# Recurrence norms: sums of squares by one product with a block matrix of ones, in place of sums by step that are widened and transposed

## What was changed

The selector becomes a 128x128 matrix with two blocks of ones, one for each sequence, and is the stationary operand; the squares are the moving one. One product gives the sum of squares on all 64 channels of a sequence at once, 128x512. The root and the reciprocal are taken at that width, in place, and one multiplication normalises the layer's output in all three layers. The copies and transposes of the inverses are gone (the layer norm ahead of layer 0 keeps its own), and with them the columns rms_s and rms_i. As the last layer's output is normalised ahead of the product with up_w, the sum to the rows is a plain addition over 512 elements, and the router's two products accumulate in one place. The placing tables are changed throughout; only some are shown.

```diff
-UP = [[5448, 5520], [7200, 7249], [8641, 8904], [10392, 10464]]
-SPREAD = [[4082, 5139, 6720, 8257], [4608, 5664, 7392, 9096], [5136, 6432, 8160, 9720]]
-RESCALE = [[1009, 1278, 1681, 2065], [1152, 1416, 1827, 2260], [1275, 1608, 2040, 2424]]
-NORMS = [[4560, 5569, 7250, 9072], [5088, 6384, 8088, 9672], [5424, 7104, 8640, 10368]]
-INVERSE = [[1128, 1394, 1825, 2258], [1274, 1584, 2018, 2401], [1345, 1801, 2161, 2592]]
-R_PLACE = [[None, None, 72, 192], [1488, 1969, 2352, 2784]]
+SPREAD = [4082, 5256, 6818, 8232]
+RESCALE = [1009, 1320, 1705, 2043]
+UP = [[5448, 5496], [6961, 7008], [8904, 9072], [10248, 10344]]
+NORMALISE = [[1128, 1416, 1848, 2280], [1248, 1560, 2040, 2401], [1345, 1729, 2208, 2544]]
+NORMS = [[4560, 5664, 7392, 9073], [5040, 6216, 8137, 9648], [5424, 6912, 8664, 10176]]
+R_PLACE = [[None, None, 72, 192], [1489, 1873, 2352, 2688]]
...
-        half_sel = sb("half_sel", [P, NB])
+        same_seq = sb("same_seq", [P, P])
...
-        NS = TPC * NB
-        rms_s = sb("rms_s", [P, HC * NS])
-        rms_i = sb("rms_i", [P, HC * NS])
...
-                g.memset(half_sel[b * DO:(b + 1) * DO, b:b + 1], 1.0)
+                g.memset(same_seq[b * DO:(b + 1) * DO, b * DO:(b + 1) * DO], 1.0)
...
-                logits = bk[cc][1][:, 0:NJ * E]
-                if f:
-
-                    v.tensor_tensor(lgr[:, :].rearrange("p (b j e) -> p b j e", b=NB, e=E),
-                                    bk[cc][1][:, NJ * E:2 * NJ * E].rearrange("p (j b e) -> p b j e", b=NB, e=E),
-                                    rms_i[:, cc * NS:(cc + 1) * NS].rearrange("p (j b) -> p b j", b=NB)[:, :, :, None]
-                                    .to_broadcast([P, NB, TPC, E]), ALU.mult)
-                    dve.drain()
-                    v.tensor_tensor(lgr[:, :], lgr[:, :], logits, ALU.add)
-                    dve.drain()
-                    logits = lgr[:, :]
-                v.tensor_tensor(jx(lgt), logits.rearrange("p (j e) -> p j e", e=E), per_j(rs[:, 0:NJ]), ALU.mult)
+                v.tensor_tensor(jx(lgt), bk[cc][1][:, 0:NJ * E].rearrange("p (j e) -> p j e", e=E), per_j(rs[:, 0:NJ]), ALU.mult)
...
 
-            def inverse(l, c):
+            def rescale(c):
+
+                cc = c % 2
+                dve.wait_ge(r_rb[c % 2], c // HC + 1)
+                dve.wait_ge(s_seq, c + 1)
+                v.tensor_tensor(seq_b[cc][:, 3:3 + CH], r_ti_b[cc], bk[cc][0][:, :], ALU.mult).then_inc(r_xx[c % 2], 1)
+
+            def normalise(l, c):
+
                 cc = c % 2
                 dve.wait_ge(r_sr[c % 2], turn(l, c))
-                one = slice(cc * NS, (cc + 1) * NS)
-                v.reciprocal(rms_i[:, one], rms_s[:, one])
-                dve.drain()
-                if l == NL - 1:
-                    return
-                v.tensor_copy(r_a_b[cc].rearrange("p (g n) -> p g n", n=DO), rms_i[:, one, None].to_broadcast([P, NS, DO])
-                              ).then_inc(r_si[c % 2], 1)
-
-            def rescale(l, c):
-
-                cc = c % 2
-                dve.wait_ge(r_rb[c % 2], turn(l, c))
-                if l == 0:
-                    dve.wait_ge(s_seq, c + 1)
-                v.tensor_tensor(seq_b[cc][:, 3:3 + CH], r_ti_b[cc], bk[cc][0][:, :], ALU.mult).then_inc(r_xx[c % 2], 1)
+                v.reciprocal(r_x_b[cc], r_x_b[cc])
+                dve.drain()
+                if l < NL - 1:
+                    v.tensor_tensor(seq_b[cc][:, 3:3 + CH], r_ti_b[cc], r_x_b[cc], ALU.mult).then_inc(r_xx[c % 2], 1)
+                else:
+                    v.tensor_tensor(r_ti_b[cc], r_ti_b[cc], r_x_b[cc], ALU.mult).then_inc(r_n[c % 2], 1)
 
             def add_recurrence(c, hh):
-
                 cc = c % 2
                 dve.wait_ge(s_up, c * 2 + hh + 1)
-                for j in range(2):
-                    for b in range(NB):
-                        r = tile_of(c, b, 2 * hh + j, 0, D)
-                        f = cc * NS + (2 * hh + j) * NB + b
-                        last = v.scalar_tensor_tensor(out=r, in0=bk[cc][b][:, j * D:(j + 1) * D], scalar=rms_i[:, f:f + 1],
-                                                      in1=r, op0=ALU.mult, op1=ALU.add)
+                for b in range(NB):
+                    r = rows_bcj[:, b, c, 2 * hh:2 * hh + 2, 0:D]
+                    last = v.tensor_tensor(r, bk[cc][b][:, :].rearrange("p (j d) -> p j d", j=2), r, ALU.add)
                 last.then_inc(s_add, 1)
...
-                a.activation(rms_s[:, cc * NS:(cc + 1) * NS], bk[cc][1][:, 0:NS], ACT.Sqrt, scale=1.0 / DO,
-                             bias=eps_rms[:, :]).then_inc(r_sr[c % 2], 1)
+                a.activation(r_x_b[cc], bk[cc][1][:, :], ACT.Sqrt, scale=1.0 / DO, bias=eps_rms[:, :]).then_inc(r_sr[c % 2], 1)
...
-                    last = t.matmul(o[:, :, j, :], lg_t[cc][:, j * P:(j + 1) * P],
-                                    pick[:, :].rearrange("p (b e) -> p b e", b=NB), start=True, stop=True)
-                if f:
-                    for j in range(TPC):
-                        last = t.matmul(bk[cc][1][:, NJ * E + j * NB * E:NJ * E + (j + 1) * NB * E],
-                                        r_ti_b[cc][:, j * P:(j + 1) * P], up_r[:, :], start=True, stop=True)
+                    tokens = slice(j * P, (j + 1) * P)
+                    last = t.matmul(o[:, :, j, :], lg_t[cc][:, tokens], pick[:, :].rearrange("p (b e) -> p b e", b=NB),
+                                    start=True, stop=not f)
+                    if f:
+                        last = t.matmul(o[:, :, j, :], r_ti_b[cc][:, tokens], up_r[:, :].rearrange("p (b e) -> p b e", b=NB),
+                                        start=False, stop=True)
                 last.then_inc(s_ls[f], 1)
...
             def norms(l, c):
+
                 pe.wait_ge(r_yk[c % 2], turn(l, c))
-                for j in range(TPC):
-                    last = t.matmul(bk[c % 2][1][:, j * NB:(j + 1) * NB], r_x_b[c % 2][:, j * P:(j + 1) * P], half_sel[:, :],
-                                    start=True, stop=True)
-                last.then_inc(r_ss[c % 2], 1)
-
-            def spread(l, c):
-                pe.wait_ge(r_si[c % 2], turn(l, c))
-                if l == 0:
-
-                    pe.wait_ge(s_lk[LN], c + 1)
+                t.matmul(bk[c % 2][1][:, :], same_seq[:, :], r_x_b[c % 2], start=True, stop=True).then_inc(r_ss[c % 2], 1)
+
+            def spread(c):
+                pe.wait_ge(r_si[c % 2], c // HC + 1)
+
+                pe.wait_ge(s_lk[LN], c + 1)
                 for j in range(TPC):
                     last = t.transpose(bk[c % 2][0][:, j * P:(j + 1) * P], r_a_b[c % 2][:, j * P:(j + 1) * P], ident[:, :])
                 last.then_inc(r_rb[c % 2], 1)
 
             def up(c, hh):
-
-                pe.wait_ge(r_sr[c % 2], turn(NL - 1, c))
+                pe.wait_ge(r_n[c % 2], c // HC + 1)
```

More of the change, by code:

```diff
@@ L33 @@
-ADD = [[1368, 1370], [1802, 1826], [2208, 2256], [2593, 2617]]
-SPREAD = [[4082, 5139, 6720, 8257], [4608, 5664, 7392, 9096], [5136, 6432, 8160, 9720]]
-RESCALE = [[1009, 1278, 1681, 2065], [1152, 1416, 1827, 2260], [1275, 1608, 2040, 2424]]
-TAP = [[1034, 1279, 1705, 2065], [1176, 1416, 1922, 2281], [1276, 1610, 2041, 2426]]
-CONVOLVE = [[1032, 1296, 1705, 2112], [1153, 1464, 1829, 2280], [1277, 1632, 2042, 2472]]
-GATES = [[4224, 5232, 6960, 8544], [4776, 5952, 7680, 9264], [5160, 6625, 8256, 10032]]
@@ L39 @@
[L39 to L44, removed]
@@ L45 @@
-NORMS = [[4560, 5569, 7250, 9072], [5088, 6384, 8088, 9672], [5424, 7104, 8640, 10368]]
-RMS_ROOT = [[1129, 1392, 1921, 2280], [1274, 1609, 2018, 2425], [1368, 1801, 2162, 2593]]
-INVERSE = [[1128, 1394, 1825, 2258], [1274, 1584, 2018, 2401], [1345, 1801, 2161, 2592]]
[L48 to L51, removed]
@@ L52 @@
-R_PLACE = [[None, None, 72, 192], [1488, 1969, 2352, 2784]]
[L53 to L61, removed]
+LN_POW = [480, 648, 840, 1010]
@@ new lines @@
+LN_WIDE = [1008, 1298, 1682, 2041]
+LN_LOGITS = [4080, 5161, 6816, 8136]
+LN_KEEP_LOGITS = [1032, 1277, 1706, 2042]
+DOWN = [4081, 5162, 6817, 8138]
+KEEP_DOWN = [1033, 1278, 1707, 2044]
+SPREAD = [4082, 5256, 6818, 8232]
+RESCALE = [1009, 1320, 1705, 2043]
+LN_MOMENTS = [[984, 985], [1273, 1296], [1656, 1680], [2017, 2018]]
+LN_TRANSPOSE = [[3984, 4032], [5088, 5136], [6672, 6720], [7944, 8088]]
+LN_KEEP = [[984, 1008], [1274, 1275], [1657, 1704], [1993, 2040]]
+UP = [[5448, 5496], [6961, 7008], [8904, 9072], [10248, 10344]]
@@ new lines @@
+ADD = [[1368, 1370], [1752, 1776], [2256, 2258], [2568, 2592]]
+NORMALISE = [[1128, 1416, 1848, 2280], [1248, 1560, 2040, 2401], [1345, 1729, 2208, 2544]]
+TAP = [[1034, 1321, 1708, 2088], [1152, 1418, 1923, 2281], [1273, 1562, 2045, 2425]]
+CONVOLVE = [[1032, 1344, 1728, 2064], [1152, 1440, 1872, 2282], [1272, 1632, 2042, 2424]]
+GATES = [[4224, 5425, 6960, 8376], [4728, 5856, 7680, 9264], [5160, 6624, 8280, 9816]]
+TANH = [[1056, 1369, 1753, 2112], [1176, 1464, 1924, 2328], [1276, 1656, 2089, 2472]]
@@ new lines @@
```

(37 more changed lines are left out.)

## What the kernel has to compute

```python
x = h
x = x + 0.5 * ffn(layernorm(x))          # 8 experts, top 1, 256 -> 1024 -> 256
x = x + recurrence(layernorm(x))
x = x + 0.5 * ffn(layernorm(x))

def recurrence(x):                        # down to 64 channels, 3 layers, up to 256
    x = x @ down_w.T
    for i in range(3):
        xc = causal_conv4(x, conv_w[i], conv_b[i])
        r, g = sigmoid(xc @ Wr[i].T + br[i]), sigmoid(xc @ Wi[i].T + bi[i])
        a = exp(8 * r * log_sigmoid(log_a[i]))
        h_t = a_t * h_prev + sqrt(max(1 - a_t**2, 0)) * (g * xc)_t
        y = h @ out_w[i].T
        x = y * rsqrt(mean(y * y, over the 64 channels) + 1e-6) * norm_w[i]
    return x @ up_w.T
```

## Baseline

| | |
|---|---|
| time, median of 3 (lowest to highest) | 769.91 us (769.01 to 770.95) |
| profiled execution, its own time | 764.02 us |
| its span | 762.2 us |
| busy in the span: PE, PEld | 681.2, 593.5 us |
| busy: DVE, ACT, POOL | 409.4, 263.4, 173.0 us |
| PE busy within 225 to 310, 340 to 500, 525 to 600 us | 83.49 of 85, 143.72 of 160, 70.79 of 75 us |
| DVE busy within the same | 55.76, 113.17, 48.03 us |
| the recurrence's transposes (L1566) and sums (L1556), first to last | 229.4 to 551.5 us |
| root of 8 columns (L1333), one | 266 ns, x12 |
| wide copy of the inverses (L1059), one | 427 ns, x8 |
| the router's two operations (L774, L779), one | 217 and 221 ns, x4 each |

### Its profile

The page is one execution under the profiler, slowest core; times in us unless marked ns, Lnnn a source line. Parts: engine busy times, 40 slices in busy tenths (PEclk is TensorE's granted clock), DMA queues, the critical chain, the costliest instruction groups (busy, mean ns, idle before and its releaser), DMA issues.

```text
span 762.2 us, 15311 instructions
## 1 busy us (share of the span) xinstructions
PE 681.2 (89%) x4350; PEld 593.5 (78%) x4350; DVE 409.4 (54%) x1427; ACT 263.4 (35%) x630; POOL 173.0 (23%) x178
## 2 busy tenths in 40 slices
PE   6547789899999999998996798998999899999993
PEld 4336778899988877888774776987889789999992
DVE  6456456333346576855878575874667333333331
ACT  3222212223244547334653454342522213222230
POOL 4622551111121111241112410241114211111111
PEclk9657899999999999999997799998999999999998
DMA  8879463665553453255244305353526445454440
GB/s 261 277 264 377 157 210 95 225 222 203 200 203 132 150 177 113 95 185 188 91 138 141 115 12 203 126 181 100 191 93 224 165 152 195 137 199 133 158 136 13
DMA packets 59919, 126.51 MB, mean 166 GB/s; under 512 B 8105, under 2 KB 36660, under 8 KB 59700
## 3 DMA queue, kind: packets, MB, share of 16 engines
q1 hardware_dynamic: 53204, 108.50, 42.7%
q0 software_dynamic: 6624, 16.92, 6.0%
HBM read 106.36 MB, written 20.35 MB: 166 GB/s over the span
## 4 chain that ended last, share of the span: by engine, by line
PE 76%; issue 8%; DVE 7%; DVEq 2%; ACT 2%; DMA 1%; another core or an unknown queue 1%; POOL 1%; SPq 0%; ACTq 0%; POOLq 0%
PE bank L1631 32%; PE bank L1645 31%; PE bank L1618 2%; PE bank L1546 2%; PE bank L1486 2%; DVE st L717 1%; PE bank L1551 1%; PE bank L1556 1%; PE bank L1538 1%; PE bank L1501 1%; PE bank L1566 1%; PE bank L1514 1%; DMA x_middle<-res,pay 1%; PE bank L1577 1%
## 5 line engine op out<-in xcount | busy, mean ns | idle before, releaser
L1645 PE MATMUL bank<-w,act_t 128*128 x1184 | 283.4, 390 | 10.8 <-issue 9.0
L1631 PE MATMUL bank<-mn_t,w 128*128 128x128 f32 x2368 | 289.1, 279 | 3.9 <-issue 3.9
L1631 PEld LDWEIGHTS bank<-mn_t,w 128*128 128x128 f32 x2368 | 280.9, 196 | 10.4 <-issue 10.1
L1645 PEld LDWEIGHTS bank<-w,act_t 128*128 128x128 f32 x1184 | 224.0, 195 | 48.9 <-issue 21.0
L1136 DVE TENSOR_SCALAR act_t<-bank,vec 128x128 f32<-128x128 f32 x296 | 83.5, 345 | 123.4 <-PE bank L1631 102.0
L1367 ACT ACTIVATE mn_t<-bank,vec 128x128 f32<-128x128 f32 x152 | 61.2, 453 | 227.8 <-PE bank L1618 208.5
L1377 ACT ACTIVATE act_t<-bank,vec 128x128 f32<-128x128 f32 x296 | 84.7, 368 | 108.2 <-PE bank L1631 77.4
L1143 DVE TENSOR_TENSOR y_b<-bank,b_all 128x256 f32<-128x256 f32 x74 | 31.4, 424 | 120.1 <-PE bank L1645 103.8
L625 POOL DMA_INDIRECT out_x<-res,pay x37 | 36.4, 983 | 241.7 <-DVE res L1149 241.1
L625 POOL DMA_INDIRECT x_middle<-res,pay x37 | 40.3, 1090 | 216.6 <-DVE res L1149 213.9
L616 POOL DMA_INDIRECT routed_rows<-rows,dest x64 | 63.2, 988 | 54.1 <-DVE dest L817 37.0
(11 more groups left out here) (211 smaller groups left out, 456.8 us busy)
## 6 DMA issues: line engine op xcount, KB each, us to landing
w<-in_L_ffn_W SPq DMA_DIRECT2D x82, 1024.0 KB
pay<-routed_rows SPq DMA_DIRECT2D x78, 130.0 KB, 2.1
rows<-in_L_attn_h SPq DMA_DIRECT2D x8, 512.0 KB, 7.2
rows<-x_middle SPq DMA_DIRECT2D x8, 512.0 KB, 4.5
routed_rows<-fill SPq DMA_DIRECT2D x2, 1040.0 KB, 10.9
b_all<-in_L_ffn_b SPq DMA_DIRECT2D x1, 1024.0 KB
routed_rows<-rows,dest POOLq DMA_INDIRECT x64
x_middle<-res,pay POOLq DMA_INDIRECT x37, 3.0
```

The source lines that it names most:

```text
L1631: last = t.matmul(b_hid[half][:, c % 4 * P:(c % 4 + 1) * P], w1[i % W1S][:, k * F + c * P:k * F + (c + 1) * P], mn_t[p][i % 2][:, k * P:(k ...
L1645: last = t.matmul(b_out[i % 2], act_t[i % 2][:, c * P:(c + 1) * P], w2[:, ds(eb * (WE // FC) + c * D, D)], start=c == 0, stop=c == FC - 1)
```

## Forecast, written ahead of the run

TensorE was taken to bound the kernel; 2.7 us less work on it plus 2 us fewer waits, about 5 us, gave 765 us, 0.6% less, with a range of 757 to 773 us.

## On the chip

Slower: a run takes 5.3% more time than it did.

The changed kernel takes 810.34 us (median of 10 runs, 806.76 to 811.81) where the kernel before takes 769.54 us (10 runs, 764.96 to 770.95): a ratio of 1.0534, 95% interval 1.0509 to 1.056, or 40.8 us more. Its profiled execution took 815.28 us, a little above those ten, with a span of 813.5 us.

What follows compares the result with a forecast made beforehand.

Steps and rivals of the forecast that it cites:

- The term that failed: VectorE, norm's reciprocal widened from 8 to 512 elements, twelve times: 686 ns against 198 ns each, adding 5.9 us.
- The price on the other side: VectorE, ahead of the experts' activations: reciprocals of 2.5 us add 20 us, delaying TensorE by some of it; about 776 us.
- that rival: VectorE: a 512-wide reciprocal costs several times a multiplication, say 2.5 us; about 776 us; slower by over 0.3%: chance 0.17.
- Neither engine is full, so most of this is hidden: VectorE and ScalarE: about 1 us and 5 us more work, mostly hidden, though both also release the experts' activations.
- The one product for the sums: TensorE, sums of squares: one 512-wide product at 0.86 us replaces eight passes at 0.79 us; twelve add 0.8 us.
- the wide root: ScalarE, the norm's root: grows from 266 to 687 ns, 5 us more in all.
- the sixteen additions: VectorE: sixteen additions over 512 in place of 32 over 256 take away about 2.2 us.
- eight groups of transposes: TensorE, turn of the inverse roots: eight groups of four removed, 0.44 us each on the chain, about 3.5 us.
- The gain of 5 us for the rest: Whole kernel: 2.7 us less on TensorE plus 2 us from fewer waits, about 5 us in sum.
- 2.7 us less work on TensorE: TensorE, net: about 3.5 us of transposes removed, 0.8 us added by the wider sums.
- 2 us from placing the last chunk earlier: TensorE's waits: 2 us fewer with the last chunk placed one to two slots earlier.

## Looking back

### Why the prediction was wrong

The main cause: the reciprocal 512 elements wide takes 3349 ns on VectorE where 8 columns took 198 ns, so the change adds 12 x 3.15 = 37.8 us to an engine whose ordered queue feeds TensorE, and the kernel is 40.8 us slower. With everything of the change kept but the reciprocal taken out (an approximate inverse folded into operations already there), the ratio to the kernel before fell from 1.053 to 0.9996. With the wide reciprocal alone added to the kernel before, unused, the ratio was 1.051.

- **The term that failed.** The prediction was 765 us, 5 us less than before. It took the wide reciprocal for another operation of that width, 686 ns, and 5.9 us more in twelve; measured it was 3349 ns, and 37.8 us more in twelve. Nothing in the trace spoke for that term: the only reciprocals there had 8 columns, and at 8 columns an operation's fixed part hides its rate (198 ns, where a copy of 8 columns took 160 to 202 ns). From the two widths the rate is (3349 - 198) / 504 = 6.25 ns an element, where a multiplication or addition takes about (685 - 425) / 256 = 1.0 ns. The Trainium skill, in "VectorE: DVE Perf Modes", section "First, the fixed hardware budget", says that the reciprocal is an iterative divide with a repeat count of 8. That an element takes several steps agrees with this trace; 8 steps at the 0.96 GHz that the same page's formulas use would be an estimated 8.3 ns an element, and the measurement of 6.25 ns decides.
- **The price on the other side was too low as well.** The prediction named a reciprocal of several times a multiplication as the strongest way to a slower kernel, with 2.5 us each and 776 us: 20 us more on VectorE, of which TensorE would feel "some". The direction of that rival was right and its size was not. It took 3.35 us, and nearly all of it was felt: 39 us for 40.2 us when twelve of them were added to the kernel before, and 5.4% of the time, some 41 us, between the changed kernel and the same without any reciprocal.
- **"Neither engine is full, so most of this is hidden" failed.** That was said of VectorE and ScalarE. VectorE is busy for 54% of the span, before and after. But between 225 and 600 us, where the recurrence lies, it had 252.03 us of work in 375 before and 268.65 us in the same stretch after, while TensorE's work there fell from 347.94 to 320.08 us. A piece of 3.35 us in an ordered queue delays what stands behind it: the experts' results and activations, and the next convolution. TensorE's waits for three results, those of the convolution, of the experts' second product and of the last normalisation, rose from 5.6 to 43.3 us. Not all of that is the reciprocal's: with it taken out the first two were still 17.2 us, while the time was that of the kernel before. With the reciprocal run behind the scan, its result unused, and a cheap approximation in its place in the norm, about 32 us of 40.1 us were still paid; the trace shows TensorE waiting there for the experts' results and the next chunk's convolution.
- **What was right in size.** The one product for the sums takes 0.87 us where 0.86 was put (eight small ones took 0.79), the wide root 689 ns (put at 687), the sixteen additions 10.3 us (put at 11.0), and eight groups of transposes are gone. The Trainium skill, in "VectorE: DVE Perf Modes", section "The TRN2 errata — SBUF-src ops pay a fixed extra latency per instruction", gives (N + 151) / 0.96 ns for a float32 addition of two tensors, 691 ns for 512 elements; the trace agrees, with 685 ns for a multiplication of that width.
- **The gain of 5 us for the rest was not seen.** It was made up of 2.7 us less work on TensorE and 2 us from placing the last chunk earlier. Without any reciprocal the changed kernel measured 0.9996 (0.9964 to 1.0027) of the kernel before with its new placing tables and 0.9968 (0.9928 to 1.0009) with those of before. TensorE's busy time in the profiled executions of these two was 680.5 and 680.7 us, against 681.2 us before: 0.5 to 0.7 us less and not 2.7, by one execution each. A gain of 2.7 us would still fit the second interval. The 2 us from placing the last chunk earlier do not show with the new tables, where TensorE's waits for the convolution were 9.5 us and for the experts' results 7.7 us, against 2.3 and 1.8 us before. That the new tables with their earlier places make these waits was argued from the traces; the intervals of the two kernels overlap.
- **The placing tables mattered for the size of the loss.** The changed kernel with its reciprocals and the tables of before took 796.63 us, a ratio of 1.037 against 1.053: 1.6% of the 5.3% comes from the new tables together with the long operation, and the tables alone, without it, cost nothing that could be measured (0.9996 and 0.9968).

### What to carry to other kernels

Take an operation's rate from a row of that operation at two widths, never from a narrow one, whose fixed part hides it, and never from another operation of the same width. Keep reciprocals on the narrow side of a widening: here 8 columns cost 0.2 us and 512 cost 3.35 us, more than the copy (0.43 us) and the turn on TensorE (0.44 us on the chain) that widening after it needs. And ask of a long operation on a half-idle engine what stands behind it in that engine's queue: the engine's busy share says nothing about it.

### What was unexpected of the hardware

- A float32 reciprocal on VectorE runs at 6.25 ns an element, about six times an addition, the same in all twelve cases (3341 to 3355 ns).
- Part of the loss shows as slower TensorE and not as waiting. In the profiled execution of the kernel before with the added reciprocals TensorE's idle time grew by 19 us only (801.7 - 701.7 against 762.2 - 681.2), while the same products took 701.7 us in place of 681.2; 10.6 us of this are in the experts' second product (294.0 against 283.4 us). After the change TensorE's work was 694.2 us.
- How much of the loss the granted clock carries stays open. Its mean was 0.908 in that execution with the added reciprocals, 0.937 before and 0.922 after the change. The four executions with the added reciprocals had 0.908 to 0.916, and the twelve of the kernel before beside them 0.928 to 0.968. But a higher mean did not go with a shorter time: of nine executions of the changed kernel with a multiplication and addition in place of the reciprocal, five at 0.931 to 0.935 took 766.8 to 769.7 us and four at 0.959 to 0.966 took 771.5 to 772.4 us. In the stretch from 225 to 310 us the changed kernel kept its clock at 1.00, the upper of two levels, with TensorE busy for 79.92 of 85 us. From 400 to 450 us, busy for 35.60 of 50 us, its mean was 0.88, between the levels; the kernel before had 0.83 in that same stretch, busy for 38.96 us, so this low clock is not shown to come from the change. The clock also differs ahead of the recurrence, where the kernels do the same: in the first 30 us it was 0.71 with the added reciprocals and 0.92 in the kernel before and after the change.
